# Rounding the second layer's values on VectorE and GpSimd instead of ScalarE

**Trace summary.** The page is one execution under the profiler, slowest core; times in us unless marked ns, Lnnn a source line. Parts: engine busy times, 40 slices in busy tenths (PEclk is TensorE's granted clock), DMA queues, the critical chain, the costliest instruction groups (busy, mean ns, idle before and its releaser), DMA issues.

```text
span 336.2 us, 5774 instructions
## 1 busy us (share of the span) xinstructions
PE 321.6 (96%) x1936; PEld 240.1 (71%) x1936; DVE 281.7 (84%) x450; ACT 252.2 (75%) x602; POOL 252.1 (75%) x247
## 2 busy tenths in 40 slices
PE   8999999999999999999999999999999999999980
PEld 3675879777786868687867686877777786867750
DVE  2778578988888888888989898898988888889766
ACT  4799644569788787879696969696978878785752
POOL 4498893447979797979697988979797979765414
PEclk9999999999999999999999999999999999999996
DMA  7879947916253425343342516161615242010103
GB/s 231 300 212 287 246 127 177 253 41 192 80 176 98 159 79 181 100 168 115 131 151 95 187 65 218 64 217 65 211 71 185 95 162 92 32 62 3 62 0 125
DMA packets 30270, 46.35 MB, mean 138 GB/s; under 512 B 2401, under 2 KB 16737, under 8 KB 30241
## 3 DMA queue, kind: packets, MB, share of 16 engines
q1 hardware_dynamic: 27264, 37.86, 37.7%
q0 software_dynamic: 2016, 7.34, 5.4%
q10 hardware_dynamic: 960, 0.79, 0.7%
HBM read 25.14 MB, written 8.39 MB: 100 GB/s over the span
## 4 chain that ended last, share of the span: by engine, by line
PE 80%; DVE 7%; ACT 5%; POOL 2%; DMA 2%; issue 1%; ACTq 0%; DVEq 0%
PE ps L597 13%; PE ps L598 13%; PE ps L599 13%; PE ps L650 7%; PE ps L644 6%; PE ps L677 6%; PE ps L854 4%; PE ps L737 4%; PE ps L772 4%; PE ps L818 4%; DMA vfd<-wv0T 2%; PE ps L742 1%; PE ps L864 1%; PE ps L750 1%; ACT kv L1112 1%
## 5 line engine op out<-in xcount | busy, mean ns | idle before, releaser
L1386 DVE TENSOR_TENSOR qkp<-ps,bufs 128x1024 f32<-128x1024 f32 x48 | 56.0, 1219 | 12.2 <-ACT bufs L1123 10.0
L492 POOL TENSOR_TENSOR bufs<-bufs,lng_twice 128x1024 f32<-128x1024 f32 x14 | 33.7, 2408 | 26.7 <-ACT bufs L1162 24.6
L481 POOL TENSOR_TENSOR qkp<-qkp 128x1024 f32<-128x1024 f32 x15 | 35.8, 2390 | 8.5 <-DVE qkp L1397 8.5
L1202 ACT ACTIVATE xp_hi<-bufs 128x512 fp32r<-128x512 f32 x28 | 17.7, 634 | 31.9 <-DVE bufs L1469 31.9
L398 POOL TENSOR_TENSOR x_lo<-x_ring,x_hi 128x1024 fp32r<-128x1024 f32 x16 | 38.0, 2376 | 4.4 <-ACT x_hi L1119 4.4
L1397 DVE TENSOR_TENSOR qkp<-ps,wn 128x1024 f32<-128x1024 f32 x31 | 37.5, 1214 | 0.0
L497 POOL TENSOR_TENSOR bufs<-bufs,lnb_row 128x1024 f32<-128x1024 f32 x14 | 33.5, 2391 | 0.1
L1123 ACT ACTIVATE bufs<-ps 128x512 f32<-128x512 f32 x32 | 19.2, 602 | 14.2 <-PE ps L599 14.2
L406 POOL TENSOR_SCALAR onehot<-idx_ring,cst 128x512 fp32r<-128x512 int32 x16 | 25.5, 1592 | 1.9 <-DVE wl_q L1408 1.3
L597 PE MATMUL ps<-x_hi,wh_q 128*128 128x512 f32 x64 | 26.3, 411 | 0.3 <-ACT k1T L1079 0.3
L1130 ACT ACTIVATE bufs<-bufs 128x256 f32<-128x256 f32 x64 | 25.7, 406 | 0.0
(11 more groups left out here) (286 smaller groups left out, 947.8 us busy)
## 6 DMA issues: line engine op xcount, KB each, us to landing
x_ring<-xT SPq DMA_DIRECT2D x16, 512.0 KB, 3.6
bufs<-x SPq DMA_DIRECT2D x16, 512.0 KB, 5.1
out<-bufs POOLq DMA_DIRECT2D x14, 512.0 KB, 3.3
idx_ring<-idx SPq DMA_DIRECT2D x16, 256.0 KB, 3.8
wkv_lo<-kv SPq DMA_DIRECT2D x32, 126.0 KB
kvs<-kv SPq DMA_DIRECT2D x30, 126.0 KB
vfd<-bufs SPq DMA_DIRECT2D x8, 256.0 KB, 5.2
qkp<-ctxT SPq DMA_DIRECT2D x2, 512.0 KB, 6.6
```

The costliest lines, as they stand in the source:

```text
L481: G.tensor_tensor(att[:, 1, :, :], att[:, 0, :, :], att[:, 1, :, :], ALU.add).then_inc(pair_ready, 1)
L492: G.tensor_tensor(zo, zn, lng_twice[:, :].unsqueeze(1).broadcast_to([P, TT, D]), ALU.mult).then_inc(zg_ready, 1)
L1386: V.tensor_tensor(qk[:, s, :, :], ps[:, bank0:bank0 + 2, :], q0, ALU.mult).then_inc(qk_ready, 1)
```

**Starting point.**

| | before |
|---|---|
| median of 3 runs | 338.12 us (338.01 to 338.43) |
| profiled execution: time, span | 338.01 us, 336.2 us |
| granted TensorE clock, mean | 0.99 |
| TensorE busy | 321.6 us (96%) |
| VectorE busy | 281.7 us (84%) |
| ScalarE busy | 252.2 us (75%) |
| GpSimd busy | 252.1 us (75%) |

**Computes.**

```python
# first layer: 16 heads, keys within 1 of each token's index, squared-ReLU weights, residual
x = _L0_xattn_ref(x, ctx_1024, itok_BxS_0_255, ...)
# second layer, over all 64 context rows
q = gelu(x @ Wq + bq)
k = gelu(ctx @ Wk + bk)
v = gelu(ctx @ Wv + bv)
w = softmax(q @ k.T)
out = (w @ v) @ Wf + bf + x
return layernorm(out) * ln_gamma + ln_beta
```

**Modification.** The four copies that round the GELU's output leave ScalarE. VectorE now rounds each chunk of the first half just ahead of its subtraction, and GpSimd each chunk of the second half just ahead of its own; the values, the tiles and the subtractions stay as they were. Both wait for the GELU of their chunk by the semaphore that it already raised; GpSimd waits for both chunks of its half.

```diff
             def split_second_values(c):
+                pool.wait_ge(v1_copied, 2 * DC)
+                G.tensor_scalar(v1T_hi[1][:, c, :], v1T[:, c, 512:1024], 1.0, None, ALU.mult).then_inc(second_hi, 1)
                 pool.wait_ge(second_hi, c + 1)
                 G.tensor_tensor(v1T_lo[1][:, c, :], v1T[:, c, 512:1024], f32_view(v1T_hi[1][:, c, :]), ALU.subtract).then_inc(second_split, 1)
...
-            def round_first_values(c):
-
-                act.wait_ge(v1_copied, c + 1)
-                act.wait_ge(v1_mm, DC)
-                A(v1T_hi[0][:, c, :], v1T[:, c, 0:512], ACT.Copy).then_inc(first_hi, 1)
-
-            def round_second_values(c):
-
-                act.wait_ge(v1_copied, DC + c + 1)
-                act.wait_ge(v1_mm, 2 * DC)
-                A(v1T_hi[1][:, c, :], v1T[:, c, 512:1024], ACT.Copy).then_inc(second_hi, 1)
-
...
                             copy_values1(0, i)
-                        for i in range(DC):
-                            round_first_values(i)
                         copy_keys1(1, 1)
...
                     copy_q0(a, 1)
-                    if f == 0:
-                        for i in range(DC):
-                            round_second_values(i)
...
             def split_first_values(c):
 
+                dve.wait_ge(v1_mm, DC)
+                dve.wait_ge(v1_copied, c + 1)
+                V.tensor_copy(v1T_hi[0][:, c, :], v1T[:, c, 0:512]).then_inc(first_hi, 1)
                 dve.wait_ge(first_hi, c + 1)
                 V.tensor_tensor(v1T_lo[0][:, c, :], v1T[:, c, 0:512], f32_view(v1T_hi[0][:, c, :]), ALU.subtract).then_inc(first_split, 1)
```

**After the run.** Run time went up by 0.58%.

| | before | after |
|---|---|---|
| median of 7 runs each | 338.04 us (337.91 to 338.43) | 339.68 us (339.49 to 340.94) |
| ratio, 95% interval | | 1.0058 (1.0040 to 1.0078) |
| profiled execution: time, span | 338.01 us, 336.2 us | 339.60 us, 337.8 us |
| TensorE busy | 321.6 us (96%) | 321.8 us (95%) |
| VectorE busy | 281.7 us | 284.0 us |

The change made the kernel 1.6 us slower, and the span grew by the same 1.6 us while TensorE's busy time stayed: TensorE waited longer.

A forecast was written before the change was run, and what follows sets the result against it. TensorE was taken to bound the stretch. ScalarE's relief gains nothing; GpSimd's 5.7 us chain, from about 44.1 to 49.8 us, uses up 2.3 us of slack and stalls TensorE: 338.12 + 0.6 = 338.7 us, within 338.3 to 339.3 us.

The forecast's parts named there:

- Where the change acts, and that the end pays for it: TensorE, busy 9 tenths or more from the second slice on, bounds the stretch; any matmul delay there is paid at the end.
- Relieving ScalarE: Taking four roundings off ScalarE, which waits for TensorE before and after them, gains nothing by itself.
- The length of GpSimd's chain: GpSimd's two roundings and two subtractions behind its pair sum: 2.55 + 2 x 1.5 + 0.1 for handovers, 5.7 us.
- VectorE's casts: VectorE's two roundings, 0.43 us each, end with its subtractions near 39.3 us; GpSimd's pair sum starts near 41.75, not 42.16.
- The forecast idle of 0.5 us: TensorE's stall ahead of its third pair of final values, once the 2.3 us slack is used up; 0.6 with restart.
- The way to the other side that I had named: GpSimd's roundings take 1.80 us, pair sum no earlier; chain ends near 50.8, TensorE stalls 1.3 to 1.5 us: 339.5 us.

**Why the prediction was wrong.**

I had forecast 338.7 us, 0.6 above before, within 338.3 to 339.3; the kernel took 339.68 us.

**Where the change acts, and that the end pays for it: right.** The forecast was that TensorE bounds the stretch and nothing gives a delay back. TensorE idled 1.52 us at 49.5 us, and the kernel took 339.68 us instead of 338.04, 1.64 more. Relieving ScalarE brought nothing, as forecast: it only waited longer ahead of its next activation (4.67 us idle instead of 3.62).

**The length of GpSimd's chain: right.** I had put rounding, remainder, rounding, remainder at 5.7 us; they took 5.67, each rounding 1.49 us. With these roundings alone, and ScalarE still rounding for VectorE, the kernel took 339.0 us over its undisturbed executions against 338.05 of before, and TensorE idled 0.93 us. This is the larger part of the loss.

**VectorE's casts: this is the step that failed.** I took 0.43 us for a cast of 128x512 from a row at the far end of the kernel, where GpSimd stood idle beside it, and concluded that VectorE would be done near 39.3 us and release GpSimd's pair sum at 41.75, 0.4 us earlier than before. (The rows give 36.9 + 2 x 0.43 + 1.71 = 39.47 us, so 39.3 was also 0.17 short of its own terms, which is small beside what follows.) Here the casts ran beside GpSimd's weight splits and took 1.41 and 0.83 us, 1.38 us more than the two I had summed. VectorE was done at 40.45 us and the pair sum started at 42.79: 1.04 us later than forecast, and the chain behind it ended at 50.83 us instead of 49.8, again 1.03 later. The forecast idle of 0.5 us became 1.52. The start of the chain is thus nearly the whole error, and the casts made it late.

**What shows it.** With GpSimd's split of one weight matrix (wh_o and wl_o) moved behind its chain, so that it was idle while VectorE cast, and the load of sequence 3 kept from becoming late by that, the casts took 0.43 and 0.42 us, the pair sum started at 41.84 us, the chain ended at 49.88, TensorE idled 0.62 us, and the kernel took 338.63 us (before beside it 338.01): each within 0.12 us of what I had forecast for the change itself. With the rounding on VectorE written as a tensor_reduce and GpSimd's order untouched, the two took 0.69 and 0.67 us, TensorE idled 1.01 us, and the kernel took 338.93 us. With VectorE's casts alone, ScalarE still rounding for GpSimd, they were as long as in the changed kernel and the time was that of before, 338.18 against 338.21 us.

**The main cause, then:** the change put two roundings of 1.49 us each on GpSimd in front of a remainder that TensorE waits for, 3.1 us more (5.67 against 2.55) on a slack of 2.3 us (0.9 us lost, the 0.15 us from the remainder's end to the next matmul included), and started that chain 0.63 us later by casts on VectorE that GpSimd's own instructions drew out (0.6 us lost). Together 1.52 us of idle TensorE; the third pair of final values started 1.63 us later, and the kernel took 1.64 us more.

The Trainium skill has a rule that bears on this, in "SBUF — State Buffer", section "Who interferes with whom": copies, casts and tensor_scalar on VectorE can enter a mode that takes the port pair it shares with GpSimd, tensor_reduce cannot, and a tensor_tensor with both inputs in SBUF contends with GpSimd's reads. The traces agree: cast 0.43 us at rest and 1.41 beside GpSimd, reduce 0.69 beside it, subtraction 0.69 at rest and 1.11 when it started 0.04 us after GpSimd's rounding. The page adds that whichever of the two issues first has the pair for its whole instruction and the other is blocked. The first cast comes near that: it started 0.17 us after GpSimd's remainder wl_o and ended at 38.25 us, 0.29 after it (37.96). The second doesn't: it ended at 39.72 us while GpSimd's rounding wk_hi, which had started before it, ran until 40.33. Nor does the subtraction of 1.11 us in the kernel where GpSimd idled beside the casts, which ended at 39.49 us while that rounding ran until 39.84. The ends of GpSimd's instructions are less exact in a profile, but in both kernels the next one, which needs the rounding's result, started 0.08 us behind the end given. Here the measurement decides: the loser is drawn out, by up to 0.98 us, but not always to the other's end.

**The way to the other side that I had named**, GpSimd's roundings at 1.80 us each and a pair sum no earlier than before, had a time of 339.5 us and a chain that ends near 50.8, both near the measured 339.68 and 50.83, but by another cause: the roundings took 1.49 us, and the chain was late because it started at 42.79 us. That the numbers meet is chance. The row that it came from was already a sign of the contention (1.80 us for GpSimd's rounding wk_hi beside VectorE's subtractions), and I had applied it to the wrong engine.

**What to carry to other kernels.**

Take the duration of a VectorE cast or subtraction from a place where GpSimd works beside it as it will at the new place: the same 128x512 cast cost 0.43 us alone and 1.41 us beside one GpSimd instruction. Before work goes to an engine whose results the bounding engine waits for, count the slack of those results, and add what the new neighbours do to the start of that chain: 2.3 us of slack was used up by 3.1 us of roundings, and a later start was then paid in full. An edit meant to isolate one cost can make another (a late weight split held back a load and cost about 0.5 us), so look for new waits in the experiment before reading its time.

**What the runs showed of the hardware.**

VectorE and GpSimd drew each other out where both worked on SBUF operands, and by how much depended on the form of the instruction. A cast of 128x512 took 0.43 us with GpSimd idle and 0.83 or 1.41 us beside it; the reduce of the same bytes 0.67 to 0.69 us in the same places; a subtraction 0.69 us with GpSimd idle and 0.69, 0.98 or 1.11 us beside it. GpSimd's rounding of 128x512 (wk_hi) took 1.50 us beside a subtraction that started after it, 1.56 beside a reduce and a subtraction, 1.80 beside the two subtractions of before, and 2.00 in the changed kernel. There two subtractions and a cast ran in its time: the subtraction that had started 0.05 us before it, and the last one, took their 0.69 us, and only the cast (0.83) and GpSimd lost time. So the loss can fall on either engine. How the two share the time within an instruction stays open; no run isolates it.
